# Outer products before projections in channel attention, and a combined dt weight with 128-row projections in the preparation of a scan

**Trace summary.** The page is one execution under the profiler, slowest core; times in us unless marked ns, Lnnn a source line. Parts: engine busy times, 40 slices in busy tenths (PEclk is TensorE's granted clock), DMA queues, the critical chain, the costliest instruction groups (busy, mean ns, idle before and its releaser), DMA issues. The chain is left out here.

```text
span 1735.0 us, 22234 instructions
## 1 busy us (share of the span) xinstructions
PE 1514.0 (87%) x7256; PEld 1179.0 (68%) x7256; DVE 1266.4 (73%) x1925; ACT 1030.3 (59%) x1593; POOL 995.4 (57%) x779
## 2 busy tenths in 40 slices
PE   6999999989998999999899989978997657777876
PEld 4886788978887898789888988855443234444542
DVE  5886778768776875777677768554575489889985
ACT  2335667667776766667667767731644745555554
POOL 5114688569758874876598566600792035555552
PEclk9999999989998998999899989989998569999898
DMA  2100000000000000000000000000000000000000
GB/s 58 31 0 1 1 1 1 1 14 1 1 1 14 1 1 15 1 1 1 15 1 2 1 14 1 1 0 0 1 0 0 1 0 1 0 1 1 1 0 28
DMA packets 7798, 9.26 MB, mean 5 GB/s; under 512 B 6208, under 2 KB 6480, under 8 KB 7248
## 3 DMA queue, kind: packets, MB, share of 16 engines
q1 hardware_dynamic: 7424, 6.42, 1.8%
q10 hardware_dynamic: 272, 1.55, 0.3%
HBM read 2.33 MB, written 1.18 MB: 2 GB/s over the span
## 5 line engine op out<-in xcount | busy, mean ns | idle before, releaser
L1192 POOL TENSOR_TENSOR hsum<-hsum,hi 128x768 f32<-128x768 f32 x252 | 463.0, 1837 | 113.5 <-ACT hi L956 81.7
L1094 DVE TENSOR_TENSOR lo<-PS,hi 128x768 fp32r<-128x768 f32 x324 | 308.3, 951 | 126.0 <-ACT hi L956 124.3
L1079 DVE TENSOR_REDUCE kmx<-PS 128x1 f32<-128x512 f32 (+1 forms) x540 | 331.5, 631 | 37.0 <-PE PS L786 33.2
L946 ACT ACTIVATE PS<-PS 128x768 f32<-128x768 f32 x324 | 258.6, 798 | 75.6 <-PE PS L813 75.6
L956 ACT CAST hi<-PS 128x768 fp32r<-128x768 f32 x324 | 259.0, 799 | 10.0
L812 PE MATMUL PS<-q_hl,k_hh 128*128 128x384 f32 x648 | 238.0, 367 | 27.5 <-DVE lo L1094 26.3
L1954 POOL TENSOR_TENSOR hc<-h,cs 128x768 f32<-128x768 f32 x96 | 175.3, 1826 | 131.2 <-DVE h L1915 130.0
L813 PE MATMUL PS<-q_hm,k_l 65*128 65x384 f32 x648 | 226.4, 349 | 0.0
L829 PE MATMUL PS<-hi,vw 128*128 128x384 f32 x648 | 226.1, 349 | 0.0
L830 PE MATMUL PS<-lo,vw 128*128 128x384 f32 x648 | 225.8, 348 | 0.0
L786 PE MATMUL PS<-k_hh,q_hl 128*128 128x512 f32 (+1 forms) x540 | 217.7, 403 | 3.2 <-DVE full L1134 2.4
(11 more groups left out here) (334 smaller groups left out, 2749.7 us busy)
## 6 DMA issues: line engine op xcount, KB each, us to landing
y<-y SPq DMA_DIRECT2D x5, 576.0 KB, 4.5
stream<-in_x ACTq DMA_DIRECT2D x1, 1152.0 KB
out<-res SPq DMA_DIRECT2D x3, 384.0 KB, 2.3
q<-qk_h SPq DMA_DIRECT2D x8, 45.6 KB
q<-qk_l SPq DMA_DIRECT2D x8, 45.6 KB
nat_conv<-in_L_conv_wc SPq DMA_DIRECT2D x2, 144.0 KB
k<-qk_h ACTq DMA_DIRECT2D x4, 45.6 KB
k<-qk_l ACTq DMA_DIRECT2D x4, 45.6 KB
```

The costliest lines, as they stand in the source:

```text
L946: act.activation(ps, ps, ACT.Exp).then_inc(S["pos"], 1)
L1079: dve.tensor_reduce(kmx[:, g % 2, t, w:w + 1], PS[:, bank(("key", g, j)), 0:min(512, N - 512 * w)], AX.X, ALU.max).then_inc(S["kred"], 1)
L1094: dve.tensor_tensor(lo[:, n % NLO, :, :], PS[:, BANK_S[n % 2]:BANK_S[n % 2] + 2, 0:CH], hi[:, n % NHI, :, :].bitcast(F32), ALU.subtract).t ...
L1192: pool.tensor_tensor(hsum[:, g % 2], before, hi[:, n % NHI].bitcast(F32), ALU.add).then_inc(S["acc"], 1)
```

**Starting point.**

| what | value |
|---|---|
| median of 3 runs | 1741.71 us (1737.66 to 1741.77) |
| the profiled execution, its own time | 1736.72 us |
| its span in the trace | 1735.0 us |
| TensorE matmul busy | 1514.0 us (87%) |
| VectorE busy | 1266.4 us (73%) |
| ScalarE busy | 1030.3 us (59%) |
| GpSimd busy | 995.4 us (57%) |
| mean granted TensorE clock | 0.923 of full speed |

**Task.**

```python
# channel attention: per head of 8 channels, over all points n
q, k, v = split(xn @ wq.T), split(xn @ wk.T), split(xn @ wv.T)
q, k = l2norm(q), l2norm(k)                       # norms over n
attn = softmax(einsum('bhcn,bhdn->bhcd', q, k) * scale)
out = einsum('bhcd,bhdn->bhcn', attn, v)          # then @ wp.T, added to x

# scan
xz = x @ W_in
xh, z = split(xz, 2)
xh = silu(causal_conv_k2(xh, conv_w, conv_b))
x_dbl = xh @ W_x                                  # dt_low (4), Bmat (16), Cmat (16)
dt = softplus(dt_low @ W_dt + b_dt)
y = selective_scan(xh, dt, Bmat, Cmat, A, D) * silu(z)
return y @ W_out
```

**Change tried.** In channel attention xn is transposed (18 tiles, up to 4 to a PSUM bank) and its outer product over the points, 128 x 128, is summed. Only then is it multiplied with the combined weight of q and k from both sides.
The weight of dt_low and the weight of dt are multiplied once, in the stage of channel attention, into one 128 x 128 weight `wx_dt`; dt's projection then reads xc itself, and the copy of dl is gone. `win3_own` holds, for each image, the projection weight in its own 64 rows and zeros in the others, so that the projections of xh and z read all 128 partitions of `stream`. The order within the preparation changes: xc of both images first, z of both images together with dt of image 0, then dt of image 1.

```diff
+        T["wx_dt"] = sb("wx_dt", [P, DI])
+        T["win3_own"] = sb("win3_own", [P, B, 2 * DI])
...
+            @block.gpsimd
+            def _(pool):
+                pool.memset(T["win3_own"][:], 0.0).then_inc(S["own"], 1)
+                pool.wait_ge(S["own"], 1)
+                for b in range(B):
+                    h = slice(b * C, (b + 1) * C)
+                    pool.tensor_copy(T["win3_own"][h, b, :], T["win3"][h, :])
+
             @block.tensor
             def _(pe):
+                pe.transpose(PS[0:DTR, 6, 0:P], T["wbc"][:, 6 * DS:6 * DS + DTR], ident[:]).then_inc(S["wx_mm"], 1)
                 ln.pe(pe)
-                for g in range(NP2):
-                    pe.wait_ge(ln.s_out, min(NCH, (2 * g + 2) * P // CH + 1))
+                pe.wait_ge(S["wx_cp"], 1)
+                pe.matmul(PS[:, 7, 0:DI], wx[:], T["wdt"][:], start=True, stop=True).then_inc(S["wx_dt_mm"], 1)
+
+                def turn(g):
+                    ts = TURNS[g]
+                    pe.wait_ge(ln.s_out, min(NCH, (ts[-1] + 1) * P // CH + 1))
                     if g >= 2:
-                        pe.wait_ge((S["qk_cp_d"], S["qk_cp_a"])[g % 2], g // 2)
-                    for j in range(2):
-                        t = 2 * g + j
-                        mm = pe.matmul(PS[:, 4 + g % 2, j * 2 * P:(j + 1) * 2 * P], xn[:, t * P:(t + 1) * P],
-                                       T["wqk2"][:], start=True, stop=True)
-                    mm.then_inc(S["qk_mm"], 1)
-
-                pe.wait_ge(S["qk_cp_d"], (NP2 + 1) // 2)
-                pe.wait_ge(S["qk_cp_a"], NP2 // 2)
+                        pe.wait_ge((S["turned_d"], S["turned_a"])[g % 2], g // 2)
+                    for j, t in enumerate(ts):
+                        mm = pe.transpose(PS[:, 4 + g % 2, j * P:(j + 1) * P], xn[:, t * P:(t + 1) * P], ident[:])
+                    mm.then_inc(S["turn"], 1)
+
+                def products(g):
+                    pe.wait_ge((S["turned_d"], S["turned_a"])[g % 2], g // 2 + 1)
+                    for t in TURNS[g]:
+                        mm = pe.matmul(PS[:, 0, 0:P], turned[:, t, :], turned[:, t, :], start=(t == 0), stop=(t == KT - 1))
+                    if g == NT - 1:
+                        mm.then_inc(S["xx_mm"], 1)
+
+                turn(0)
+                for g in range(NT):
+                    if g + 1 < NT:
+                        turn(g + 1)
+                    products(g)
+                pe.wait_ge(S["xx"], 1)
+                pe.matmul(PS[:, 1, 0:2 * P], gram[:], T["wqk2"][:], start=True, stop=True).then_inc(S["xxw_mm"], 1)
                 for k in range(2):
-                    for t in range(KT):
-                        mm = pe.matmul(PS[:, 6 + k, 0:2 * P], qk[:, t, k * P:(k + 1) * P], qk[:, t, :],
-                                       start=(t == 0), stop=(t == KT - 1))
-                    mm.then_inc(S["gram"], 1)
+                    pe.wait_ge(S["xxw"], k + 1)
+                    pe.matmul(PS[:, 6 + k, 0:(k + 1) * P], T["wqk2"][:, k * P:(k + 1) * P], half_done[:, 0:(k + 1) * P],
+                              start=True, stop=True).then_inc(S["gram"], 1)
...
                 def _(pe):
                     def project(n, w, mm, cp, bank):
                         b, c = TS[n]
-                        h = slice(b * C, (b + 1) * C)
                         if n >= 2:
                             pe.wait_ge(S[cp], n - 1)
-                        pe.matmul(PS[:, bank + n % 2, 0:CH], T["win3"][h, w * DI:(w + 1) * DI], stream[h, chunk(c)],
+                        pe.matmul(PS[:, bank + n % 2, 0:CH], T["win3_own"][:, b, w * DI:(w + 1) * DI], stream[:, chunk(c)],
                                   start=True, stop=True).then_inc(S[mm], 1)
...
+                    def spread(n):
+                        b, c = TS[n]
+                        pe.wait_ge(S["xc"], b + 1)
+                        if n >= 2:
+                            pe.wait_ge(S["bc"], n - 1)
+                        pe.matmul(PS[:, 4 + n % 2, 0:CH], T["wbc"][:], xc[:, b, chunk(c)], start=True, stop=True
+                                  ).then_inc(S["bc_mm"], 1)
+
+                    def delta(n):
+                        b, c = TS[n]
+                        if n >= 2:
+                            pe.wait_ge(S["abs"], n - 1)
+                        else:
+                            pe.wait_ge(S["xh"], len(TS))
+                        pe.matmul(PS[:, n % 2, 0:CH], T["wx_dt"][:], xc[:, b, chunk(c)], start=True, stop=True
+                                  ).then_inc(S["dt_mm"], 1)
+
                     for b in range(B):
...
+                        for k in range(NCH):
+                            if b == 0:
+                                project(2 * k, 1, "z_mm", "sz", 2)
+                                project(2 * k + 1, 1, "z_mm", "sz", 2)
+                            spread(b * NCH + k)
+                            delta(b * NCH + k)
...
                     for b in range(B):
-                        image = [(b * NCH + c, c) for c in range(NCH)]
                         act.wait_ge(S["conv2"], b + 1)
                         act.activation(xc[:, b, :], conv[:, b, :], ACT.Silu).then_inc(S["xc"], 1)
-                        for n, c in image:
-                            act.wait_ge(S["z_mm"], n + 1)
-                            act.activation(sz[:, b, chunk(c)], PS[:, 2 + n % 2, 0:CH], ACT.Silu).then_inc(S["sz"], 1)
-                        for n, c in image:
-                            act.wait_ge(S["bc_mm"], n + 1)
-                            act.copy(dl[:, b, chunk(c)], PS[DL:DL + DTR, 4 + n % 2, 0:CH]).then_inc(S["dl"], 1)
...
+                    for b in range(B):
+                        for k in range(NCH):
+                            if b == 0:
+                                gate(2 * k)
+                                gate(2 * k + 1)
+                            both(b * NCH + k)
                         act.wait_ge(S["abs"], (b + 1) * NCH)
                         act.activation(e[:, b, :], mag[:, b, :], ACT.Exp, scale=-1.0).then_inc(S["exp"], 1)
                         act.wait_ge(S["exp"], b + 1)
```

More of the change, by code:

```diff
@@ L1350, in channel_attention @@
         ln = LayerNorm(nc, T, sem, sb, "ln1_", stream, xn, T["ln1w"], T["ln1b"], xc, sq)
-        qk = sb("qk2", [P, KT, 2 * P])
+        turned = sb("turned2", [P, KT, P])
+        gram = sb("gram2", [P, P])
+        wx = sb("wx2", [DTR, P])
+        half_done = sb("gram_qk2", [P, 2 * P])
         junk = sb("junk2", [P, 2, P])
@@ L1366, in channel_attention @@
         joined = sb("joined2", [P, P])
-        S = {n: sem("l2_" + n) for n in ("qk_mm", "qk_cp_d", "qk_cp_a", "gram", "norm2", "norm", "normg", "rnorm", "kq", "kqT",
+        S = {n: sem("l2_" + n) for n in ("own", "wx_mm", "wx_cp", "wx_dt_mm", "turn", "turned_d", "turned_a", "xx_mm", "xx", "xxw_mm", "xxw", "gram", "norm2", "norm", "normg", "rnorm", "kq", "kqT",
                                          "logit", "neg", "exp", "inv", "attn", "mix_mm", "mix", "join_mm", "join",
                                          "out", "added")}
-        NP2 = KT // 2
@@ L1372, in channel_attention, with turned_part @@
-        with nc.Block() as block:
+        TURNS = [range(g, min(g + 4, KT)) for g in range(0, KT, 4)]
+        NT = len(TURNS)
+        def turned_part(g):
+            ts = TURNS[g]
+            return turned[:, ts[0]:ts[-1] + 1, :], PS[:, 4 + g % 2, 0:len(ts) * P].rearrange("p (j c) -> p j c", c=P)
+        with nc.Block() as block:
+            @block.gpsimd
[5 more added lines that the diff above has]
+                    pool.tensor_copy(T["win3_own"][h, b, :], T["win3"][h, :])
@@ L1386, in _ @@
-                pe.wait_ge(S["qk_cp_d"], (NP2 + 1) // 2)
-                pe.wait_ge(S["qk_cp_a"], NP2 // 2)
+                pe.wait_ge(S["wx_cp"], 1)
+                pe.matmul(PS[:, 7, 0:DI], wx[:], T["wdt"][:], start=True, stop=True).then_inc(S["wx_dt_mm"], 1)
+                def turn(g):
+                    ts = TURNS[g]
+                    pe.wait_ge(ln.s_out, min(NCH, (ts[-1] + 1) * P // CH + 1))
+                    if g >= 2:
+                        pe.wait_ge((S["turned_d"], S["turned_a"])[g % 2], g // 2)
+                    for j, t in enumerate(ts):
+                        mm = pe.transpose(PS[:, 4 + g % 2, j * P:(j + 1) * P], xn[:, t * P:(t + 1) * P], ident[:])
+                    mm.then_inc(S["turn"], 1)
@@ L1408, in _ @@
                 ln.dve(dve)
[L1409 to L1412, removed]
+                for g in range(0, NT, 2):
+                    dst, src = turned_part(g)
+                    dve.wait_ge(S["turn"], g + 1)
+                    dve.tensor_copy(dst, src).then_inc(S["turned_d"], 1)
+                dve.wait_ge(S["xx_mm"], 1)
+                dve.tensor_copy(gram[:], PS[:, 0, 0:P]).then_inc(S["xx"], 1)
+                dve.wait_ge(S["xxw_mm"], 1)
+                for k in range(2):
```

(25 more changed lines are left out.)

**After the run.** Faster: a run takes 1.2% less time than it did.

The changed kernel takes 1714.55 us in the median of 4 runs (1713.25 to 1727.65), the kernel before 1739.68 us in runs beside it (4 runs, 1735.86 to 1741.77). A fifth run of the changed kernel is on record with 1720.31 us. The ratio is 0.9878, with a 95% interval of 0.9833 to 0.9924: 21 us faster by the ratio (the medians lie 25 us apart), 8 us further than the 13.5 us that were forecast.

A forecast was written before the change was run, and what follows sets the result against it. The prediction took chains of short steps to set both stages' time, with TensorE bounding channel attention. About 10.5 us there plus 3 us in scan preparation gave 13.5 us saved: 1728 us, range 1721 to 1734.

The forecast's parts named there:

- the 13.5 us that were forecast: Whole kernel: sum of about 10.5 us saved in channel attention and 3 us in scan preparation.
- Direction and place: Channel attention and scan preparation: chains of short steps set the time, so savings come off the end; 0.93 faster.
- The first step that failed: Channel attention: transposes, outer products and small products replace a 27.5 us stretch, bringing the norms about 10.5 us earlier.
- bound by a weight load of 0.21 us: Channel attention: weight loads, not columns, bound the 36 records of 128 columns, taking 7 to 8 us.
- 18 transposes at 0.2 us each: Channel attention: the added transposes take about 4 us, by an estimate.
- the forecast 14 us with the slow start: Channel attention: 12 us for transposes and outer products, 2 us more for TensorE's slow pace at the start.
- The second step that failed: Scan preparation: it saves less than channel attention; the scan starts 3 us earlier than its 1401 us.
- image 0 would end where it did before: Scan preparation: with image 1's gates moved into it, image 0 still ends near 1352 us.
- image 1's later products would run at the slow pace: Scan preparation: they wait for bc copies until about 1369 us, then take 2.7 us a step.
- the case of a slow TensorE through image 0: Scan preparation: 24 products in 32 us, preparation 7 us longer, attention saving 5 us, 1743.7 us; no separate chance given.

**Why the prediction was right about the direction and wrong about the size.**

The main cause of the measured gain (1739.68 to 1714.55 us in the medians, 21 us by the ratio of 0.9878) is channel attention: with it changed alone its stage took 43.1 us instead of 59.5 us. The preparation of the scan gives another 6 to 10 us (78.2, 75.5 and 76.5 us in three traces, 85.4 and 84.3 us in two traces of the old one). 16.2 and 7.2 us are 23.4 us in the profiled pair.

Direction and place were right: channel attention was bound by TensorE, the outer products first took most of the work of its longest stretch away (27.5 us became 8.2 us), and the saving came off the end, as both stages are chains.

The first step that failed is a size. The prediction held that 36 matmul records of 128 columns would be bound by a weight load of 0.21 us, 7 to 8 us in all, put 18 transposes at 0.2 us each, and so had the norms of q and k come 10.5 us earlier. They came 16.2 us earlier, counted from the start of the first normalized chunk (28.5 us before, 12.3 us after). At the full clock eight such records took 1.06 us, 0.13 us each, loads included, and four transposes 0.60 to 0.70 us; transposes and products together were done in 8.2 us instead of the forecast 14 us with the slow start. The 0.21 us was read from loads that stood between 256-column products. When each outer product was streamed twice, into 256 columns, the same loads again showed 0.20 us each, eight records took 1.89 us, and the stage grew by 3.3 us. The length shown for the load followed the columns of the product, and was not a bound of its own.

The Trainium skill, page "TensorE: Matmul & The Clock Gate", section "LDWEIGHTS (loading the stationary operand)", sets a load's time by its columns alone, 128 columns divided by 1.2 in ns; by an estimate from that page this is 0.107 us. The trace is in keeping with it in that record and load together ran at 0.13 us each at the full clock; what was shown around wider products was longer.

The second step that failed is the preparation, forecast at 3 us and measured at 7.2 us. The prediction said that image 0 would end where it did before, and that image 1's later products would run at the slow pace, 2.7 us a step. Image 0 ended 33.4 us into the stage instead of 35.5 us. Image 1's products came back at 1366.2 us at the slow pace, as said, but only the first of the four steps took 2.7 us; the others took 1.8, 1.3 and 1.4 us, as the clock was back at 1.00 from 1370.0 us, and image 1's exponential began 60.4 us into the stage instead of 67.9 us. This slow stretch of image 1 lasted 3.0 to 5.2 us in five traces in which its products are the same, so about 2 us of such a stretch can come and go by themselves.

What the prediction didn't weigh is that the padded rows matter. It took the case of a slow TensorE through image 0 for the way to the other side, with the preparation 7 us longer and only 5 us saved in channel attention. Part of that case came when z was projected over 64 rows again and nothing else was changed: TensorE stayed at a granted clock of 0.50 for 11.5 us while busy for 11.48 us of them, and was at 0.99 after that. The preparation took 84.1 us (and 84.1 us with xh on 64 rows as well), no longer than before, and channel attention still saved 16 us. Against 84.3 and 85.4 us in two traces of the old preparation, changed order and combined weight with 64 rows thus gain 0.2 to 1.3 us; 128 rows in the old order gained 2 to 3 us (82.4 us, one trace); both together gained 6 to 10 us. The gain is an interaction, shown by stage lengths from eight traces. The medians cannot show it: with z alone on 64 rows the ratio was 0.9878, as for the whole change. Order and combined weight were not run apart. A part that the combined weight may have in it is not shown: in the old preparation dt's products read the 4 rows of dl, and among them the granted clock fell from 1.00 (1338.5 to 1344.9 us, TensorE busy for 4.84 of 6.40 us) to 0.50 (1346.0 to 1350.5 us, busy throughout); in the changed kernel they read 128 rows, and it was 1.00 from 1336.0 to 1348.5 us.

The clock showed two paces, and a slow one after idling: after 5.9 us without a product it was 0.51 in the first 4 us of the transposes, and 1.00 in the next. The Trainium skill, the same page, Part 1 "The HAM clock gate", says that the throttled state is the default and that activity releases it. The trace agrees with that. That 128 rows brought the fast pace back sooner than 64 is what these runs show, in image 0 of the new order (5 us against 11.5 and 11.4 us) and in image 1 of the old one (4.2 us against 9.8 and 10.1 us); why is not settled.

The rest is the movement of the stages that the change doesn't touch. The code ahead of channel attention took 1133 to 1151 us in eight traces, at granted clocks of 0.94 to 0.96. The feed-forward net took 116.4 to 117.5 us in four traces and 120 us in four; all four of the latter have the changed channel attention, but so have two of the former, so no cause is shown; the four longer ones show a granted clock of 0.79 to 0.81 in a stretch of 7 us near its end, the four shorter 1.00. A range of 13 us around a sum is too narrow where untouched stages take up to 18 us more in one trace than in another.

**What to carry to other kernels.**

Before a weight load is taken for a bound, compare it with the columns of the products that it stands between: a load row as long as its product row does not say which of the two set the pace. Where many columns are multiplied by weights only to be summed over, sum the outer products first and multiply once; here that made a stretch of 27.5 us one of 8.2 us, and three small products behind it cost under 3 us. A projection padded from 64 to 128 rows cost nothing per product here (2.93 us for four records at the slow pace, either way), and is worth one run wherever a chain begins with a slow TensorE.

**What the runs showed of the hardware that was not expected.**

With TensorE busy almost without a gap, the granted clock stayed at 0.50 (1.2 GHz) for 11.5 us when the z projections ran on 64 rows, and for 5 us when the same loop, entered after 1.6 us of idling either time, ran on 128 rows; of two more traces on 128 rows, one was back at 1.00 within the first z step and the other never fell. An fp32 transpose of 128 x 128 shows one record and a product two (18 and 36 records for 18 tiles). And one kernel's time, on one core, moved by up to 23 us between runs (1702.62 to 1725.56 us with z alone on 64 rows), and the same instructions ahead of channel attention took up to 18 us longer in one trace than in another.
